# Two-layer vision kernel on eight cores: fills, norms, ScalarE's order and one side job per superstep moved

## The chip, the cores and the metric

The kernel runs as one program on the eight cores of a Trainium2 chip. Each core works on four of the 32 images and the cores do not talk to each other. The metric is the device time of the slowest core in microseconds (us). A core has five engines with queues of their own: TensorE (PE in the profile, its weight loads PEld), VectorE (DVE), ScalarE (ACT), GpSimd (POOL) and SyncE (SP), which issues most DMAs. They meet only at semaphores.

## What is computed

Both layers add a branch to x, after a group norm (32 groups of 6 channels over an image of 192x56x56, float32).

```python
# layer 0: context clusters, 8 heads of 32 channels, 2x2 folds of 28x28 pixels, 4 centres each
cn = centers / clip(norm(centers)); xn = xf / clip(norm(xf))
sim = sigmoid(beta + alpha * einsum('bmc,bnc->bmn', cn, xn))
mask = one_hot(argmax(sim, axis=1)); sim = sim * mask
agg = (einsum('bmn,bnc->bmc', sim, vf) + center_values) / (mask.sum(-1) + 1)
x = x + conv1x1(fold_back(einsum('bmn,bmc->bnc', sim, agg)), W2, b2)
# layer 1: 7x7 neighbourhood attention, 6 heads of 32 channels
attn = softmax(q . k at 49 offsets + bias_table); out = sum(attn * v at 49 offsets)
x = x + conv1x1(out, proj_w, proj_b)
```

## The kernel before, in words

**Supersteps.** Every engine runs the same loop over supersteps g. One image takes SS = 37 of them. The attention of an image works in 8-row bands and pairs of heads: each superstep takes two "duos" of up to two window columns. In superstep g TensorE makes the scores of step g (`scores`, L1156, into the psS banks), the attention products of step g-3 (`attend`, L1133) and the transposes of the probabilities of step g-2 (`turn`, L1167), and after those the side jobs of the superstep (`fill`). VectorE adds the bias mask and takes the maxima (`maxima`, L738), divides the probabilities (L972) and empties its side jobs. ScalarE takes the exponents of the first duo, copies the first turned duo (`copy_turned`, L591), and later the same for the second duo.

**Side jobs.** `plan` gives each superstep a list JOBS[g]: q, k and v projections of a band ("qk", L1008; "v", L1016), output projections ("proj", L1022), and the layer-0 work of the next image ("mean", "centres", "spread", "pixels", "feat" L1060, "tok" L1066, "sums" L1074 to L1082, "simT", "agg", "gout", "out0" L1109). So while image n attends, image n+1 is clustered beside it. A job is filled by TensorE into one of two PSUM banks (psX, by the job's number modulo 2) and emptied by VectorE or ScalarE (`emptier`). `fill` waits until the job two numbers earlier is emptied. All queues are in order.

**The first image** has nothing to hide behind: supersteps -37 to -1 hold its layer 0 alone. In it each group of four rows ("chunk", seven of them) is normalised into xtok by GpSimd (L534), TensorE makes cosines and features, ScalarE squares them, VectorE sums the squares (L916) and turns them with cosines into an argmax in four stages at the supersteps in COSINES, MINIMA, FIRSTS_OF and MASKS (for chunks 0 to 3 and 4 to 6). The norms of image 0 are inverted by a square root on ScalarE (L714) and a reciprocal on VectorE (L773); those of the other images by a power on GpSimd (L543). WARM lists supersteps of the first image after which TensorE multiplies the identity with itself some times (L1186), writing a bank that nothing reads then.

**ScalarE's order** in a superstep: exponents of duo 1 (L583), turned duo 1, those jobs that `early` names (the first of the list, until their costs pass 20), turned duo 2, exponents of duo 2, the other jobs.

**The start.** GpSimd fills constants, among them kpad (L512), VectorE the row of ones in both x buffers (L718, L982). TensorE waits for all of these (s_init, s_rows) before its first matmul (L1032), which gives the stand-in mean nshift (L834) that ScalarE's squares (L617) need.

## Time and profile before

| | before |
|---|---|
| median of 3 runs | 1033.7 us (1032.2 to 1034.35) |
| the profiled execution's own time | 1035.17 us |
| its span on the slowest core (core 4) | 1033.4 us |
| spans of the eight cores | 1017.7 to 1033.4 us |
| TensorE busy | 930.4 us, 90% of the span |
| VectorE, ScalarE, GpSimd busy | 674.5, 638.3, 204.8 us |
| granted TensorE clock, mean of the cores | 0.972 (core 4) to 0.990 (core 7) |
| share of the chain that ended last | PE 70%, ACT 12%, DVE 11%, issue 5% |

Busy time is what an engine worked; the chain that ended last is followed back from the last instruction to what released each. A granted clock of 1.00 is 2.4 GHz and 0.50 is 1.2 GHz, so a matmul takes about twice as long at 0.50. TensorE is busy nearly all the time, so what counts is where it is not, and where it works at the lower clock.

### The profile page before, as it was taken

The page shows a single profiled execution, that of the slowest core. Times are in us where ns is not written, and L with a number is a line of the kernel's source. Part 1 is how long each engine was busy: PE and PEld are TensorE (multiplying, and loading weights), DVE is VectorE, ACT ScalarE, POOL GpSimd, SP SyncE. Part 2 cuts the span into 40 slices and gives each one's busy share as a digit, 9 for nine tenths or more (in the row PEclk, how much of TensorE's full clock was granted, in tenths as well). Part 3 has the DMA queues.
Part 4 walks back from the last instruction along what each step waited for, and adds up shares of the span by engine and source line. Part 5 has one row for each costly group of instructions (what it writes and reads, how often), then busy time and mean ns, then how long its engine had stood idle before and what let it go on. Part 6 is the DMA issues. An engine that isn't in the chain of part 4 may idle for free.

```text
span 1033.4 us, 28130 instructions; the slowest of 8 cores (1017.7 to 1033.4 us)
## 1 busy us (share of the span) xinstructions
PE 930.4 (90%) x10810; PEld 620.9 (60%) x10810; DVE 674.5 (65%) x2209; ACT 638.3 (62%) x2065; POOL 204.8 (20%) x183
## 2 busy tenths in 40 slices
PE   0788898999989999999989999999998999999987
PEld 0556555666666666666666566666666575666654
DVE  5346567645677768655577768755586767566673
ACT  3142349555566769565655768755655776777784
POOL 3330000265620000245730000226640000000000
PEclk9997999999999999899999999899999999999998
DMA  7130031202104042203015041222013031122230
GB/s 178 25 91 18 1 74 38 53 17 63 44 16 95 28 103 55 57 7 78 16 37 102 15 98 46 52 39 52 8 45 69 15 77 34 46 59 56 59 66 28
DMA packets 58861, 53.15 MB, mean 51 GB/s; under 512 B 10196, under 2 KB 55960, under 8 KB 58728
## 3 DMA queue, kind: packets, MB, share of 16 engines
q1 hardware_dynamic: 57380, 50.64, 21.3%
q8 instruction: 87, 1.43, 0.6%
q10 hardware_dynamic: 1348, 0.71, 0.4%
q14 instruction: 46, 0.38, 0.1%
HBM read 31.11 MB, written 20.28 MB: 50 GB/s over the span
## 4 chain that ended last, share of the span: by engine, by line
PE 70%; ACT 12%; DVE 11%; issue 5%; DMA 1%; SPq 0%; POOL 0%; ACTq 0%; DVEq 0%; POOLq 0%
PE bank L1167 11%; PE bank L1060 9%; PE bank L1156 9%; PE bank L1022 9%; PE bank L1008 8%; PE bank L1133 7%; PE bank L1016 6%; PE bank L1109 5%; ACT prob L583 4%; ACT probT L591 3%; DVE msc L738 2%; PE bank L1186 2%; DVE prob L972 2%; DVE nrm L916 1%; ACT sq L617 1%
## 5 line engine op out<-in xcount | busy, mean ns | idle before, releaser
L583 ACT ACTIVATE prob<-msc,nmx 128x196 f32<-128x196 f32 x588 | 263.4, 452 | 207.2 <-PE bank L1167 134.1
L738 DVE CUSTOM_DVE_ANT_0 msc<-bank,bmask 128x196 f32<-128x196 f32 x588 | 177.0, 357 | 92.2 <-PE bank L1156 90.6
L591 ACT ACTIVATE probT<-bank 112x512 f32<-112x512 f32 (+1 forms) x296 | 166.4, 578 | 2.3 <-PE bank L1167 1.8
L1167 PE MATMUL bank<-id_s,prob 128*112 128x128 f32 x1176 | 163.1, 283 | 0.0
L972 DVE TENSOR_TENSOR prob<-prob,rden 128x784 f32<-128x784 f32 x148 | 144.4, 976 | 5.1
L1008 PE MATMUL bank<-xband,qk_s 96*128 96x448 f32 x336 | 143.9, 558 | 0.4 <-DVE kpad L807 0.4
L1156 PE MATMUL bank<-kpad,qwin 32*64 32x196 f32 x2352 | 134.9, 340 | 3.8 <-DVE nmx L738 3.1
L1167 PEld LDWEIGHTS bank<-id_s,prob 128*112 128x112 f32 x1176 | 126.5, 135 | 14.0 <-issue 0.8
L1060 PE MATMUL bank<-wq,xtok 97*112 97x288 f32 x448 | 125.9, 418 | 8.2 <-DVE xT L861 3.7
L543 POOL TENSOR_TENSOR nrm<-nrm,nhalf 112x16 f32<-112x16 f32 x42 | 120.8, 2891 | 34.4 <-DVE nrm L916 34.4
L1133 PE MATMUL bank<-probT,vring 112*32 112x64 f32 (+1 forms) x4704 | 107.5, 225 | 19.6 <-ACT probT L591 18.7
L1156 PEld LDWEIGHTS bank<-kpad,qwin 32*64 32x64 f32 x2352 | 75.5, 131 | 77.4 <-issue 60.6
L1133 PEld LDWEIGHTS bank<-probT,vring 112*32 112x32 f32 (+1 forms) x4704 | 76.9, 111 | 70.5 <-issue 37.1
L583 ACT ACTIVATION_READ_ACCUMULATOR prob<-msc,nmx 128x1 f32 x588 | 112.5, 191 | 0.0
L1060 PEld LDWEIGHTS bank<-wq,xtok 97*112 97x112 f32 x448 | 75.2, 179 | 47.0 <-DVE xT L861 8.0
L652 ACT ACTIVATE sq<-bank 112x256 f32<-112x256 f32 x112 | 42.7, 381 | 89.6 <-PE bank L1060 88.7
L1022 PE MATMUL bank<-ochan,pt_s 128*128 128x448 f32 x224 | 96.4, 556 | 1.6 <-ACT ochan L611 1.0
L817 DVE SCALAR_TENSOR_TENSOR xbuf<-bank,cols,xbuf 96x448 f32<-96x448 f32 x56 | 37.8, 679 | 88.9 <-PE bank L1022 88.9
L534 POOL TENSOR_SCALAR xtok<-xbuf,rstd,nmr 97x224 f32<-97x224 f32 (+1 forms) x112 | 62.9, 574 | 162.2 <-DVE xT L861 144.1
L523 POOL TENSOR_TENSOR rstd<-veps,half 96x2 f32<-96x2 f32 x8 | 5.6, 695 | 421.9 <-DVE veps L829 421.9
L617 ACT ACTIVATE sq<-xbuf,nshift 96x784 f32<-96x784 f32 x64 | 60.6, 946 | 41.9 <-DVE nshift L837 25.6
L1008 PEld LDWEIGHTS bank<-xband,qk_s 96*128 96x128 f32 x336 | 60.7, 195 | 39.7 <-issue 37.9
(134 smaller groups left out, 1040.0 us busy)
## 6 DMA issues: line engine op xcount, KB each, us to landing
vring<-value_map SPq DMA_DIRECT2D x256, 73.5 KB
value_map<-vst SPq DMA_DIRECT2D x56, 168.0 KB
out<-xbuf SPq DMA_DIRECT2D x56, 168.0 KB, 2.3
xbuf<-in_x SPq DMA_DIRECT2D x12, 672.0 KB, 5.9
xbuf<-in_x SPq DMA_DIRECT2D x4, 336.0 KB, 7.7
mask_scratch<-in_table SPq DMA_DIRECT2D x48, 1.5 KB
wq<-in_w1t ACTq DMA_DIRECT2D x2, 192.0 KB
mask_scratch<-bmask SPq DMA_DIRECT2D x1, 294.0 KB
```

The lines of the kernel that those rows point to most:

```text
L543: nc.gpsimd.tensor_tensor(q, q, nhalf[0:TOK, 0:1].broadcast_to([TOK, 16]), ALU.pow).then_inc(s_root.sem, 1)
L583: last = nc.scalar.activation(prob[:, n % PROBS, j, 0:NK], msc[:, n % SCORED, j, :], ACT.Exp, bias=nmx[:, n % SCORED, j:j + 1], scale=-1.0 ...
L591: nc.scalar.activation(probT[:, d % 2, 0:m], psT[d % 2][0:KA, 0:m], ACT.Copy).then_inc(s_trs.sem, 1)
L617: nc.scalar.activation(junk, xbuf[img % 2][0:HC, t, PIECE * k:PIECE * k + PIECE], ACT.Square, bias=nshift[:, t:t + 1], scale=1.0, accum_ou ...
L738: last = nc.vector.tensor_tensor_reduce(out=msc[:, n % SCORED, j, :], in0=psS[j][:, NK * (n % 2):NK * (n % 2) + NK], in1=bmask[:, pair, :] ...
L972: nc.vector.tensor_tensor(four, four, rden[:, :, None].broadcast_to([128, 4, NK]), ALU.mult).then_inc(s_norm.sem, 1)
L1008: last = mm(ps[:, 0:BAND], qk_s[:, t, 128 * k:128 * k + 128], xband[0:HC, (NBAND * img + b) % 2, t, :], start=(t == 0), stop=(t == 1))
L1022: last = mm(ps[:, 0:BAND], pt_s[:, e, HC * t:HC * t + 128], ochan[:, e, :], start=(e == 0), stop=(e == 1))
L1060: last = mm(ps[0:TOK, 0:D0 + HM], xtok[0:KP[t], c % 2, t, TOK * f:TOK * f + TOK], wq[0:KP[t], t, f // 2, HM * (f % 2):HM * (f % 2) + D0 + ...
L1133: last = mm(psO[0 if four else 1][q0:q0 + DH, 64 * c:64 * c + 64], vring[0:p, (STRIPS * img + ub + k) % VRING, c, v:v + DH], probT[0:p, d ...
L1156: last = mm(psS[j][64 * e:64 * e + 64, NK * (d % 2):NK * (d % 2) + NK], qwin[p0:p0 + DH, (NBAND * img + b) % 3, half, c, :], keys, start=T ...
L1167: last = mm_t(psT[d % 2][0:KA, 256 * j + 128 * k:256 * j + 128 * k + 128], prob[:, (STEPS * img + d) % PROBS, j, KA * k:KA * k + KA], id_s ...
```

## The change

In words, in the order of the program:

- **Start.** TensorE no longer waits for the fill of kpad nor for the ones of the second x buffer; GpSimd fills kpad last, VectorE fills the ones in superstep 12 of the first image. VectorE empties the first "shift" ahead of its next pixel sums. ScalarE does one small Square first.
- **First image.** VectorE normalises the chunks (the new `chunk`), after the centres' norms and after each "tok" pair; GpSimd inverts the token norms by its power, as in the other images, so the Sqrt, its two table loads and the reciprocal go. The argmax stages of chunks 0 to 3 come one superstep earlier (in all images). The identity matmuls are set anew: 12 between the shift and the mean, 4+8 ahead of "spread", and 8, 5, 7x5 and 3 inside "sums", each group behind a wait on the step of the chain before; 4, 9 and 12 after. Those after the spread and the pixels go.
- **All images.** "mean" 0 is last in its superstep rather than first, band 6 makes its queries 0 before its queries 2, and in the last image VectorE empties queries 0 of bands 2 to 6.
- **ScalarE's order.** `early` goes; the jobs that ScalarE empties are interleaved one by one with the second duo: job, turned duo 2, job, one exponent, job, the other exponent, the rest.
- **TensorE's order.** The first side job of a superstep (unless "mean" or "sums") is filled between scores and attention products.

```diff
@@ -82,16 +82,13 @@
 MEAN0, CENTRE, CHUNKS, SUMS, OUT, MEAN1, HEAD = 7, 8, 11, 26, 28, 32, 33
-COSINES, MINIMA, FIRSTS_OF, MASKS = (18, 23), (20, 24), (21, 25), (22, 25)
+COSINES, MINIMA, FIRSTS_OF, MASKS = (18, 23), (19, 24), (20, 25), (21, 25)
 ADDED, SQUARED = (1, 2, 3, MEAN0 - 1), (2, 3, 4, MEAN0 - 1)
 FEATS = SUMS - 5 - CHUNKS + 1
 BANDS = {2: (1, 4), 3: (5, 9), 4: (10, 14), 5: (15, 20), 6: (21, 25)}
-WARM = {-SS + CHUNKS - 2: 12, -SS + CHUNKS - 1: 8, -SS + SUMS - 4: 20, -SS + SUMS - 3: 20, -SS + SUMS - 2: 16,
-        -SS + SUMS: 6, -SS + OUT - 1: 12, -SS + MEAN1: 16}
-COST = {"qk": 15, "v": 13, "proj": 15, "feat": 10, "tok": 6, "out0": 10, "sums": 30, "simT": 7}
 def cluster_jobs(img):
...
     put(ADDED[0] + 1, 0, "shift", 0)
-    put(MEAN0, 0, "mean", 0)
+    put(MEAN0, 2, "mean", 0)
     put(CENTRE, 2, "centres")
...
             continue
-        for n, job in enumerate((("qk", b, 1), ("qk", b, 2), ("qk", b, 0), ("v", b, 0), ("v", b, 1))):
+        pairs = (0, 2) if b == NBAND - 1 else (2, 0)
+        for n, job in enumerate((("qk", b, 1), ("qk", b, pairs[0]), ("qk", b, pairs[1]), ("v", b, 0), ("v", b, 1))):
             put(lo + n * (hi - lo) // 4, *job)
...
     by = BY[job[0]]
+    if job[0] == "qk" and job[3] == 0 and job[1] == B - 1 and job[2] > 1:
+        return "dve"
     return by if isinstance(by, str) else by[job[3]]
...
+WARM = {-SS + MEAN0 - 2: 12, -SS + SUMS: 4, -SS + OUT - 1: 9, -SS + MEAN1: 12}
 ORDERED = [job for g in sorted(JOBS) for job in JOBS[g]]
 INDEX = {job: n for n, job in enumerate(ORDERED)}
...
-    cost, out = 0, []
-    for job in JOBS[g]:
-        cost += COST.get(job[0], 8)
-        if cost <= 20:
-            out.append(job)
-    return out
+def for_scalar(g):
+    return [job for job in JOBS[g] if emptier(job) == "act" or (job[0] == "qk" and job[3] == 2)]
...
-            nc.gpsimd.memset(kpad[:, :, :], 0.0).then_inc(s_init.sem, 1)
             nc.gpsimd.memset(FOLDS, 0.0).then_inc(s_folds.sem, 1)
             pool.wait_ge(s_folds.sem, 1)
             for f in range(4):
                 nc.gpsimd.memset(FOLDS[HM * f:HM * f + HM, f:f + 1], 1.0).then_inc(s_folds.sem, 1)
             pool.wait_ge(s_folds.sem, 5)
+            nc.gpsimd.memset(kpad[:, :, :], 0.0).then_inc(s_frames.sem, 1)
+            pool.wait_ge(s_frames.sem, 1)
             pool.wait_ge(s_init.sem, INITS)
-            pool.wait_ge(s_rows.sem, 5)
+            pool.wait_ge(s_rows.sem, 4)
             def inverse_std(img, g):
...
                 inverse_std(img, 0)
-                chunk(img, 0)
+                if img == 1:
+                    pool.wait_ge(s_rows.sem, 5)
+                if img:
+                    chunk(img, 0)
                 pool.wait_ge(s_cn2.sem, s_cn2.at(img, 1))
                 nc.gpsimd.tensor_tensor(rcn[:, :], cn2[:, :], nhalf[0:16, 0:HEADS0], ALU.pow).then_inc(s_crt.sem, 1)
-                chunk(img, 1)
+                if img:
+                    chunk(img, 1)
                 for c in range(2, TT):
-                    chunk(img, c)
                     if img:
-                        inverse_norms(img, c - 2)
-                if img:
-                    inverse_norms(img, TT - 2)
-                    inverse_norms(img, TT - 1)
+                        chunk(img, c)
+                    inverse_norms(img, c - 2)
+                inverse_norms(img, TT - 2)
+                inverse_norms(img, TT - 1)
                 inverse_std(img, 1)
...
+            nc.scalar.activation(sq[:, 0:1], ones[:, :], ACT.Square).then_inc(s_sq0.sem, 1)
+            act.wait_ge(s_sq0.sem, 1)
...
-            def exponents(img, d):
+            def exponent(img, d, j):
...
-                                                bias=nmx[:, n % SCORED, j:j + 1], scale=-1.0,
-                                                accum_out=den[:, n // 2 % 2, 2 * (n % 2) + j:2 * (n % 2) + j + 1])
-                last.then_inc(s_exp.sem, 1)
+                last = nc.scalar.activation(prob[:, n % PROBS, j, 0:NK], msc[:, n % SCORED, j, :], ACT.Exp,
+                                            bias=nmx[:, n % SCORED, j:j + 1], scale=-1.0,
+                                            accum_out=den[:, n // 2 % 2, 2 * (n % 2) + j:2 * (n % 2) + j + 1])
+                if j == len(DUOS[d]) - 1:
+                    last.then_inc(s_exp.sem, 1)
...
                             some = cosv[:, lo:hi, :].rearrange("p c n -> p (c n)")
                             nc.scalar.activation(some, some, ACT.Exp, bias=NBETA, scale=NA).then_inc(s_e.sem, 1)
-                for job in first:
-                    if emptier(job) == "act" or (job[0] == "qk" and job[3] == 2):
-                        empty(job)
+                for job in mine[0:1]:
+                    empty(job)
                 for img, d in turned[1:2]:
                     copy_turned(img, d)
+                for job in mine[1:2]:
+                    empty(job)
                 for img, d in now[1:2]:
-                    exponents(img, d)
-                for job in JOBS[g]:
-                    if job not in first and (emptier(job) == "act" or (job[0] == "qk" and job[3] == 2)):
-                        empty(job)
+                    exponent(img, d, 0)
+                for job in mine[2:3]:
+                    empty(job)
+                for img, d in now[1:2]:
+                    exponent(img, d, 1)
+                for job in mine[3:]:
+                    empty(job)
                 if g == -SS + SUMS:
...
                             squares(own, 2 * PIECES + 2 * n, [(n // 2, 2 * (n % 2))])
-                    for part, (lo, hi) in enumerate(PARTS):
-                        if own == 0 and k == COSINES[part] - 1:
-                            act.wait_ge(s_nd.sem, 2 * hi)
-                            nc.scalar.activation(nrm[:, 32 * lo:32 * hi], nrm[:, 32 * lo:32 * hi], ACT.Sqrt).then_inc(s_norms.sem, 1)
...
+            def chunk(c):
+                for t in range(2):
+                    for fh in range(2):
+                        src = rows(xbuf[0][0:KP[t], t, :])[:, FOLD * fh + TR * c:FOLD * fh + TR * c + TR, :]
+                        dst = xtok[0:KP[t], c % 2, t, 2 * TOK * fh:2 * TOK * fh + 2 * TOK]
+                        last = nc.vector.tensor_scalar(dst.rearrange("p (f r c) -> p f r c", f=2, r=TR),
+                                                       src.rearrange("p r (f c) -> p f r c", f=2),
+                                                       rstd[0:KP[t], 0, t:t + 1], nmr[0:KP[t], 0, t:t + 1], ALU.mult, ALU.add)
+                last.then_inc(s_xtok.sem, 1)
...
                 done = 7 * part
                 if stage == "cosines":
-                    if img:
-                        dve.wait_ge(s_root.sem, s_root.at(img - 1, 2 * hi))
-                    else:
-                        dve.wait_ge(s_norms.sem, part + 1)
-                        nc.vector.tensor_scalar(norms, norms, 1.0e-12, None, ALU.max).then_inc(s_inverse.sem, 1)
-                        dve.wait_ge(s_inverse.sem, 2 * part + 1)
-                        nc.vector.reciprocal(norms, norms).then_inc(s_inverse.sem, 1)
-                        dve.wait_ge(s_inverse.sem, 2 * part + 2)
+                    dve.wait_ge(s_root.sem, s_root.at(img, 2 * hi))
                     dve.wait_ge(s_emp["act"].sem, EMPTIED["feat", img, hi - 1, 3])
                     nc.vector.scalar_tensor_tensor(sims, wide(norms), 1.0e12, sims, ALU.min, ALU.mult).then_inc(s_z.sem, 1)
...
                     b = job[2]
-                    if job[3] == 1:
+                    if job[3] == 0:
+                        windows = ps[:, 0:BAND].rearrange("p (r n c) -> p n r c", n=NBAND, c=QB)
+                        dst = qwin[:, (NBAND * img + b) % 3, 0, :, :].rearrange("p n (r c) -> p n r c", c=QB)
...
                         .then_inc(done, 1)
+                    if img == 0 and h == 1 and c + 2 < TT:
+                        chunk(c + 2)
                 elif kind == "sums":
...
                         .then_inc(s_cn2.sem, 1)
+                    if img == 0:
+                        chunk(0)
+                        chunk(1)
...
             for g in range(-SS, END):
+                if g == -SS + HEAD:
+                    dve.wait_ge(s_frames.sem, 1)
...
                     maxima(img, d)
-                for job in JOBS[g]:
-                    if job[0] == "mean":
-                        empty(job)
+                urgent = [job for job in JOBS[g] if job[0] == "mean" and job[2] == 1 or job[0] == "shift" and job[2] == 0]
+                for job in urgent:
+                    empty(job)
                 for img, d in duos(g - 1)[1:2]:
...
                 for job in JOBS[g]:
-                    if emptier(job) == "dve" and job[0] != "mean":
+                    if emptier(job) == "dve" and job not in urgent:
                         empty(job)
                 if lay:
                     after_jobs(*lay)
-                if g == -SS + 1:
+                if g == -SS + CHUNKS + 1:
                     nc.vector.memset(xbuf[1][HC:HC + 1, 0, :], 1.0).then_inc(s_rows.sem, 1)
                 if g == -SS + COSINES[0]:
...
             mm, mm_t = nc.tensor.matmul, nc.tensor.transpose
+            def warm(n):
+                for _ in range(n):
+                    mm_t(psS[0][:, 0:128], id_s[:, :], id_s[:, :])
...
                 elif kind == "spread":
+                    if img == 0:
+                        pe.wait_ge(s_csq.sem, 1)
+                        warm(4)
+                        pe.wait_ge(s_cn2.sem, 1)
+                        warm(8)
                     pe.wait_ge(s_cunit.sem, s_cunit.at(img, 1))
                     for m in range(2):
...
                     if img == 0:
+                        pe.wait_ge(s_nd.sem, 2 * TT)
+                        warm(8)
+                        pe.wait_ge(s_root.sem, 2 * TT)
+                        warm(5)
+                        pe.wait_ge(s_e.sem, 2)
+                        for step in range(8, 15):
+                            warm(5)
+                            pe.wait_ge(s_chain.sem, step)
+                        warm(3)
                         pe.wait_ge(s_rest.sem, 16 * len(RESTS))
...
             pe.wait_ge(s_init.sem, INITS)
-            pe.wait_ge(s_rows.sem, 5)
+            pe.wait_ge(s_rows.sem, 4)
             for g in range(-SS, END):
                 if duos(g):
                     scores(*divmod(g, SS))
+                ahead = [job for job in JOBS[g][0:1] if job[0] not in ("mean", "sums")]
+                for job in ahead:
+                    fill(job)
                 if duos(g - ATTEND):
                     attend(*divmod(g - ATTEND, SS))
                 if duos(g - TURN):
                     turn(*divmod(g - TURN, SS))
-                for job in JOBS[g]:
+                for job in JOBS[g][len(ahead):]:
                     fill(job)
                 if g in WARM:
-                    for _ in range(WARM[g]):
-                        mm_t(psS[0][:, 0:128], id_s[:, :], id_s[:, :])
+                    warm(WARM[g])
 # ---- launch: eight cores, B images each; the weights go to every core ----
```

The first piece of the program on VectorE (L899 before and L920 now are the pixel sums, L834 and L853 the emptying of the shift, L982 the ones of the second buffer), before:

```order
L723 MEMSET nmr 1x4
L899 TENSOR_REDUCE psums<-xbuf 96x4 x2
L982 MEMSET xbuf 1x3136
L899 TENSOR_REDUCE psums<-xbuf 96x4 x2
L834 TENSOR_SCALAR nshift<-bank 96x2
L899 TENSOR_REDUCE psums<-xbuf 96x4 x4
L750 TENSOR_REDUCE ssum<-psums 96x2
```

and now:

```order
L734 MEMSET nmr 1x4
L920 TENSOR_REDUCE psums<-xbuf 96x4 x2
L853 TENSOR_SCALAR nshift<-bank 96x2
L920 TENSOR_REDUCE psums<-xbuf 96x4 x6
L772 TENSOR_REDUCE ssum<-psums 96x2
```

The fill has left this place and nshift has moved ahead of the second pair of sums.

TensorE at supersteps 6, 7 and 8 of an image that attends (L1156/L1201 scores, L1133/L1178 attention, L1167/L1212 transposes, L1008/L1039 a qk job, L1025 and L1027/L1056 and L1058 the mean, L1016/L1047 a v job), before:

```order
L1156 MATMUL bank<-kpad,qwin 64x196 x8
L1133 MATMUL bank<-probT,vring 32x64 x16
L1167 MATMUL bank<-id_s,prob 112x128 x8
L1025 MATMUL bank<-ssum,g_s 96x2
L1027 MATMUL bank<-ssq,g_s 96x8
L1008 MATMUL bank<-xband,qk_s 128x448 x2
L1156 MATMUL bank<-kpad,qwin 64x196 x8
L1133 MATMUL bank<-probT,vring 32x64 x16
L1167 MATMUL bank<-id_s,prob 112x128 x8
L1016 MATMUL bank<-vt_s,xband 112x192 x4
```

and now:

```order
L1201 MATMUL bank<-kpad,qwin 64x196 x8
L1039 MATMUL bank<-xband,qk_s 128x448 x2
L1178 MATMUL bank<-probT,vring 32x64 x16
L1212 MATMUL bank<-id_s,prob 112x128 x8
L1056 MATMUL bank<-ssum,g_s 96x2
L1058 MATMUL bank<-ssq,g_s 96x8
L1201 MATMUL bank<-kpad,qwin 64x196 x8
L1047 MATMUL bank<-vt_s,xband 112x192 x4
L1178 MATMUL bank<-probT,vring 32x64 x16
L1212 MATMUL bank<-id_s,prob 112x128 x8
```

The qk and the v job stand in front of the attention, and the mean has come behind everything else of its superstep.

ScalarE at superstep 12 of such an image (L591/L600 a turned duo, L583/L591 exponents, L636/L645 the queries, L652 and L654/L661 and L663 two "feat" jobs), before:

```order
L583 ACTIVATE prob,den<-msc,nmx 128x196 x2
L591 ACTIVATE probT<-bank 112x512 x2
L583 ACTIVATE prob,den<-msc,nmx 128x196 x2
L636 ACTIVATE qwin<-bank,derived 128x448
L652 ACTIVATE sq<-bank 112x256
L654 ACTIVATE cosv<-bank 112x32
L652 ACTIVATE sq<-bank 112x256
L654 ACTIVATE cosv<-bank 112x32
```

and now:

```order
L591 ACTIVATE prob,den<-msc,nmx 128x196 x2
L600 ACTIVATE probT<-bank 112x512
L645 ACTIVATE qwin<-bank,derived 128x448
L600 ACTIVATE probT<-bank 112x512
L661 ACTIVATE sq<-bank 112x256
L663 ACTIVATE cosv<-bank 112x32
L591 ACTIVATE prob,den<-msc,nmx 128x196
L661 ACTIVATE sq<-bank 112x256
L663 ACTIVATE cosv<-bank 112x32
```

The second turned duo now waits behind the emptying of the queries, and the second pair of exponents behind two jobs.

## Rows read from the trace of the kernel before

**Rows 1.** Spans and mean granted clock of the slowest and the fastest core.
```profile
core 4: 1033.4 us, clock 0.972
core 7: 1017.7 us, clock 0.990
```

**Rows 2.** Stretches of the slowest core: busy us (instructions) of each engine, clock, DMA.
```profile
core 4: us, PE busy (x) PEld busy (x) DVE busy (x) ACT busy (x) POOL busy (x), PEclk, DMA share, GB/s
71.00:84.00 13.00, 10.67 (x40) 7.00 (x39) 6.55 (x12) 5.77 (x17) 0.87 (x2) 0.74 0.66 162
95.00:111.00 16.00, 14.82 (x160) 10.77 (x161) 5.18 (x14) 0.02 (x1) 0.00 (x0) 0.70 0.00 1
130.00:1033.00 903.00, 845.13 (x10326) 560.66 (x10325) 609.41 (x2060) 599.98 (x1966) 177.18 (x135) 0.98 0.22 50
```

**Rows 3.** Timeline of the start: start us, us, engine, line, operation, idle before.
```profile
10.64 2.67 DVE L982 MEMSET xbuf<- 1x3136 f32 x1 [0.71 <-issue]
...
13.57 0.45 PE L1032 MATMUL bank<-psums,g_s 96*96 96x2 f32 x2 [13.57 <-DVE xbuf L982]
...
15.10 0.15 DVE L834 TENSOR_SCALAR nshift<-bank 96x2 f32<-96x2 f32 x1
...
16.61 0.95 ACT L617 ACTIVATE sq<-xbuf,nshift 96x784 f32<-96x784 f32 x1
...
25.16 0.19 ACT L617 ACTIVATION_READ_ACCUMULATOR sq<-xbuf,nshift 96x1 f32 x1
```

**Rows 4.** Loads: of the identity (issued at 1.20), of the four x groups (to 2.2).
```profile
DMA to landing us min/median/max: 9.3/9.3/9.3
...
DMA to landing us min/median/max: 7.3/11.5/14.6
```

**Rows 5.** Timeline of the first image's centres, spread and pixels.
```profile
32.37 1.63 POOL L549 TENSOR_TENSOR rcn<-cn,nhalf 16x8 f32<-16x8 f32 x1 [2.51 <-DVE cn L930]
...
34.88 2.82 PE L1186 MATMUL bank<-id_s 128*128 128x128 f32 x12
...
34.99 0.74 DVE L849 TENSOR_TENSOR cbd<-bank,cmask_s 128x16 f32<-128x16 f32 x8 [0.55 <-PE bank L1047]
...
37.50 1.45 PE L1052 MATMUL bank<-cbd,w1n_s 128*97 128x64 f32 x8
```

**Rows 6.** Timeline: first squared norms, the stall at 71 us, the last argmax.
```profile
42.83 0.69 DVE L916 TENSOR_REDUCE nrm<-sq 112x16 f32<-112x512 f32 x1 [3.23 <-ACT cosv L654]
...
73.55 1.84 PE L1060 MATMUL bank<-wq,xtok 97*112 97x288 f32 x4 [2.11 <-ACT cosv L654]
...
88.76 0.56 DVE L776 SCALAR_TENSOR_TENSOR cosv<-nrm,cosv 112x384 f32<-112x384 f32 x1
...
94.08 0.56 DVE L796 TENSOR_TENSOR cosv<-xtok,nrm 112x384 f32<-112x384 f32 x1
```

**Rows 7.** Timeline of an attending image: GpSimd's power beside VectorE's band normalisation.
```profile
226.14 5.75 POOL L543 TENSOR_TENSOR nrm<-nrm,nhalf 112x16 f32<-112x16 f32 x2
230.65 0.92 DVE L727 TENSOR_SCALAR xband<-xbuf,rstd,nmr 97x448 f32<-97x448 f32 x2
```

**Rows 8.** Chain that ended last: the sums of images 0 and 1.
```profile
95.83 4.64 PE bank L1078 x54
...
313.71 2.41 PE bank L1078 x54
```

**Rows 9.** Timeline of TensorE at superstep 7 of image 1 and after.
```profile
415.44 0.49 PE L1027 MATMUL bank<-ssq,g_s 96*96 96x8 f32 x2 [1.34 <-ACT sq L617]
415.78 3.33 PE L1008 MATMUL bank<-xband,qk_s 96*128 96x448 f32 x4
419.05 1.58 PE L1156 MATMUL bank<-kpad,qwin 32*64 32x196 f32 x16
```

**Rows 10.** Timeline of TensorE at superstep 24 of image 0's attention.
```profile
298.93 0.43 PE L1133 MATMUL bank<-probT,vring 112*32 112x64 f32 x16 [1.33 <-ACT probT L591]
```

**Rows 11.** Timeline of TensorE: a qk job in an undisturbed superstep.
```profile
611.37 1.67 PE L1008 MATMUL bank<-xband,qk_s 96*128 96x448 f32 x4
```

20 lines of the change are left out of this document (11 added, 9 removed).

## The prediction, made before the changed kernel ran

> **What bounds the kernel now.** The page comes first: TensorE is busy 930 of 1033 us, no other engine over two thirds. The spans and clocks of the cores come next: core 4 ends 15.7 us after core 7 and has the lower mean clock [rows 1]. The same program runs on both, so most of that difference is time at TensorE's lower level (1.2 instead of 2.4 GHz). Then the stretches: from 130 us on TensorE is busy 845 of 903 us [rows 2]. Only 58 us there are idle, beside what the clock takes. Ahead of 130 us lies the first image, where 1033 - 903 = 130 us pass and TensorE works only 85 of them, partly slowly: the clock is 0.74 from 71 to 84 us and 0.70 from 95 to 111 us [rows 2]. So there are two accounts: the latency of the first image, and in the rest the few waits of TensorE with the lower clock behind them. The timelines of both say which wait ends last.
>
> **The start.** TensorE's first matmul runs at 13.57 us, right behind the 2.67 us fill of the second buffer's ones, which ended at 13.31; nshift comes at 15.10 only, as it stands behind another pair of sums, and the first square at 16.61 behind a table load [rows 3]. The eight squares end at 25.35, and that ends the stage. With the fill gone the identity is the last to arrive: 1.20 + 9.3 = 10.5 us [rows 4]. The matmul's 0.45 and some 0.2 of handing over give nshift at 11.2 and, the table being loaded by then, squares from 11.4. They take as long as now, 25.35 - 16.61 = 8.7, so they end at 20.1. The last x group lands at 2.2 + 14.6 = 16.8 [rows 4], before the last two squares and the last sums need it. Gain 5.2. If x came 2 us later the gain would be 3.5.
>
> **Centres to pixels.** The pixels wait for cbd, ready at 34.99 + 0.74 = 35.7, but the matmuls start at 37.50, behind twelve identity matmuls of 2.82 [rows 5]. Those go: -1.7. The eight behind the pixels go too, about 0.5 of which stood ahead of the first feature matmul. New on VectorE are two chunks (8 instructions of 224 columns) between the centres' norms and their scaling. No such instruction is in the trace. One of 448 columns takes 0.92 / 2 = 0.46 [rows 7], so half as many columns cost between 0.23 and 0.46. I take 0.3, nearer the lower end because the work is per column. That is 2.4 us, of which GpSimd's 1.63 [rows 5] covers all but 0.8 us. Net gain of the part 1.7 - 0.8 + 0.5 = 1.4, and between 0.2 and 2.0 with the two ends of that price (8 x 0.46 or 8 x 0.23, less 1.63).
>
> **Chunks to the argmax.** GpSimd's power now runs in the first image, 14 times. Two take 5.75 [rows 7], so 14 take 40.3 us and GpSimd has hardly a pause. The first squared norms are ready at 42.83 + 0.69 = 43.5 [rows 6]; less 5.2 and 1.4 that is 36.9. The powers end at 77.2. From there the chain is the one of before, from the last cosines (88.76) to the end of the last product (94.08 + 0.56 = 94.6) [rows 6]: 5.9 us. The sums start at about 83.2 instead of 94.8, -11.6 since the start of the program, or 5.0 beyond the first two parts. What this part removes is the stall at 71 to 73.5 us, where TensorE waited 2.11 for ScalarE [rows 6], which was loading the tables of Sqrt and Exp, and the low clock after it (13 x 0.26 = 3.4 us [rows 2]). VectorE gets five more chunks (1.2 us each) and the 2.67 us fill; it worked about half of this time, so I cost them at nothing. If that cover fails, its sums of squares come up to 2.7 late once: +2.7.
>
> The Trainium skill, SBUF — State Buffer, section "SBUF: two separate sides", says that VectorE in a two-port mode and GpSimd lock each other out for whole instructions. By it a chunk on VectorE could wait for a whole power, up to 2.9 us each time and some 14 us in all, where the sum has nothing. The trace has the pair: a power runs from 226.14 to 231.89, and beside it two band normalisations of the same kind take 0.92 together [rows 7], which shows no lock. Hence it is a rival, not part of the sum.
>
> **Sums to the first attention.** The 54 matmuls of the sums take 4.64 in image 0 and 2.41 in image 1 [rows 8], the clock being 0.70 there [rows 2]. The new identity matmuls keep TensorE at work during the chain. If the clock holds, 2.2 are saved. If it is low when they begin, it is otherwise: the twelve behind the spread, which followed a long idle time, took 2.82 / 12 = 0.235 each [rows 5]. The 38 behind the last exponent would take 8.9 us at that pace, and the chain they stand beside lasts 4.6, so the sums would start up to 4.3 later. I take -2.2, with +2 as the other end. Fewer identity matmuls ahead of the first band: -1. First image in all: -5.2 - 1.4 - 5.0 - 2.2 - 1.0 = -14.8.
>
> **Superstep 7.** TensorE waits 1.34 for the squares ahead of the mean's second matmul, the clock falls, and the qk job behind it takes 3.33 instead of 1.67, the scores 1.58, of which half is lost [rows 9, 11]: 1.34 + 1.66 + 0.79 = 3.8. Now the qk job stands ahead, the mean comes 1.5 us later, and the squares (415.4) are done then. Three images: -11.4. On a core whose clock held anyway it is -4.
>
> **Supersteps 22 to 24.** TensorE waits 1.33 for the second turned duo [rows 10]. It was late since VectorE's maxima came late, behind masks of the argmax that now stand one superstep earlier. Between 0 and 1.33 plus as much again for the clock behind it; I take 2 per image: -6.
>
> **The side job ahead.** Where TensorE waits for turned probabilities the job fills the wait. But the distance from a transposition to the next attention stays the same in a row of one-job supersteps: what came behind the transposes comes before the attention. So only uneven ones gain, and I take -2. Against it, a job so early can find its input late: in the last image a band's normalisation ends about 0.9 us after the scores, three times, and "pixels", "agg" and "out0" follow their forerunners with only the scores between: about 0.4 each, nine times. Together +6, of which the shorter queue behind takes back a third: +4. ScalarE's order costs between -0.2 and +0.2 in each of 111 supersteps, by the half-microsecond a 196-column exponent moves; taken as 0. Loop in all: -11.4 - 6 - 2 + 4 = -15.4.
>
> **Sum.** 1035.17 - 14.8 - 15.4 = 1005.0. The profiled execution was 1.5 above the median of the runs shown, so the forecast for the median is 1003.5 us. Its own range: the start's 2, the cover's 2.7, the warm chain's 4 and the loop's 6 either way, not all at once: 994 to 1013.
>
> **Rivals.**
> - *Only the first image pays.* The jobs ahead and ScalarE's order take back what the loop gains: each late copy stops the in-order TensorE. For it: the loop is 94% busy already [rows 2]. Against it: the wait of superstep 7 has one cause, and it moves. 1033.7 - 14.8 = 1019.
> - *The clock doesn't follow.* The idle goes but the low stretches stay or turn up elsewhere: without the 2.2, the 3.4 (of the 5.0) and 3 x 2.45 in superstep 7, and without half of the 6, 16 us fewer: 1019 as well. For it: core 7 with few low stretches still spans 1017.7.
> - *The lock.* Five chunks in the run of powers wait up to 2.9 each, 14 us in all: 1017. It is the skill's rule of above; the trace speaks against it.
> - *More than forecast.* The job ahead covers most of what TensorE waits in the loop: another 12 of the 58 idle us: 991.
> - *Slower.* One mechanism: the job ahead needs one of two banks, and the job two numbers before was filled just one score block earlier; TensorE stands ahead of the attention until VectorE or ScalarE has emptied it, the transposes come late, ScalarE's exponents wait for them, and the next emptying is late again. At 0.45 us in each of some 90 supersteps with jobs this is 40 us, and 1003.5 + 40 = 1043; it decides from 0.34 on. Against it: VectorE and ScalarE have a third of the loop free [rows 2].
>
> **Chances.** Forecast 0.60, only the first image 0.14, clock 0.09, lock 0.03, more 0.09, slower 0.05. The range of 8 in 10 reaches from 991 to 1019. Differences within 0.2% (2 us) can't be told from none. Faster 0.93, same 0.02, slower 0.05.
>
> **What would show it.** The first matmul near 10.6 us and the last square near 20; the pixels near 31.4; an unbroken row of 14 powers on GpSimd that ends near 77; the sums near 83 with 54 matmuls in 2.4 us; no PE wait for squares in superstep 7 and a qk job of 1.67 there; a period of the attending images of 234 us or less. The forecast is wrong if TensorE waits at its first job of a superstep for a bank more than 0.3 us on average, or if powers and chunks stretch each other.

## The result: 4.7% slower, where 3% faster was forecast

The changed kernel takes 1082.07 us, the median of 4 runs (1080.99 to 1082.96). The kernel before, in the same comparison, takes 1032.95 us (1032.2 to 1034.35). The ratio is 1.0473, with a 95% interval of 1.0455 to 1.0492. The forecast was 1003.5. Executions in which the cores of one die ran slower as a whole, or that lie over 1.5% above the kernel's fastest, are left out of the medians here and below.

| | before | after |
|---|---|---|
| span of the slowest core | 1033.4 (core 4) | 1080.6 (core 3) |
| spans of the eight cores | 1017.7 to 1033.4 | 1071.2 to 1080.6 |
| TensorE, VectorE, ScalarE busy | 930.4, 674.5, 638.3 | 963.9, 683.6, 628.8 |
| first scores of image 0 | 139.0 | 138.1 |
| two attending images beside a clustering one (core 4 before, core 3 after) | 238.9, 239.0 | 251.7, 255.9 |

From the page of the profiled execution after: the granted clock in 40 slices, and the costliest group with the idle time before it and what ended that.

```profile
PEclk9988898999899999999899899899999989999999
...
L591 ACT ACTIVATE prob<-msc,nmx 128x196 f32<-128x196 f32 x588 | 264.5, 453 | 278.0 <-PE bank L1212 258.1
```

The windows of after, to be set beside [rows 2] (from, to, length; busy time with instruction count of PE, PEld, DVE, ACT, POOL; granted clock; DMA share; GB/s):

```profile
13.00:31.00 18.00, 6.44 (x24) 4.03 (x24) 10.20 (x35) 5.76 (x12) 4.10 (x2) 1.00 0.55 139
31.00:95.00 64.00, 52.19 (x224) 37.29 (x225) 36.04 (x72) 14.67 (x60) 40.26 (x14) 0.87 0.20 44
95.00:111.00 16.00, 13.94 (x168) 9.26 (x166) 6.73 (x19) 2.08 (x4) 0.00 (x0) 1.00 0.00 1
111.00:130.00 19.00, 15.70 (x55) 9.70 (x55) 9.77 (x36) 6.74 (x14) 0.69 (x1) 0.82 0.00 1
130.00:1080.00 950.00, 872.52 (x10320) 561.50 (x10319) 612.38 (x2065) 595.50 (x1960) 177.06 (x135) 0.97 0.20 47
```

The start and the sums gained, the chunks in between lost most of it again, and the loop behind 130 us took 950 us instead of 903. ScalarE's exponents (L591) wait 258.1 us for the transposes of TensorE (L1212); before it was 134.1, as this row of ScalarE's waits in the kernel before has it (what waits, for what; us in total, times, the longest).

```profile
ACT prob L583 <- PE bank L1167: 134.1, 89, 4.1
```

**Where the loop lost.** A superstep begins with its scores, so the distances between scores can be laid side by side. Most of them repeat within 0.02 us from kernel to kernel where nothing was changed, and this makes the table below sharp. Each number is the sum over the superstep's three or four occurrences, in us:

| superstep | after - before | what the trace shows there |
|---|---|---|
| 33 | +12.4 | the v job ahead waits for the band normalisation |
| 20 | +9.4 | VectorE has the minima ahead of maxima and of a copy for which TensorE waits |
| 19, 14, 13, 2, 18 | +7.2, +3.8, +2.9, +2.6, +2.3 | third jobs wait for their bank, at times with the lower clock behind |
| 8 | +4.5 | the lower clock behind the wait of superstep 7 |
| 0, 21, 31, 34, 36 and others | +0.2 each time | no wait: a full matmul job now stands between two groups of small matmuls |
| 4, 28 | +2.0, +1.5 | not followed up |
| 7 | -5.9 | forecast -11.4 |
| 24, 23 | -5.9, -3.2 | forecast -6 |

Superstep 33 of the second image, after. The first column is the start, the second the busy time, and the brackets hold the wait ahead of the row and what ended it:

```profile
608.54 0.90 PE L1201 MATMUL bank<-kpad,qwin 32*64 32x196 f32 x16
611.58 2.87 PE L1047 MATMUL bank<-vt_s,xband 97*112 97x192 f32 x8 [2.14 <-DVE xband L738]
614.38 1.08 PE L1178 MATMUL bank<-probT,vring 112*32 112x64 f32 x32
615.39 1.96 PE L1212 MATMUL bank<-id_s,prob 128*112 128x128 f32 x8
617.14 1.96 PE L1047 MATMUL bank<-vt_s,xband 97*112 97x192 f32 x8
```

The eight v matmuls take 1.47 us elsewhere. Here the wait of 2.14 is followed by the lower clock: 2.87, 1.08 where the attention products take 0.66, and 1.96 where the transposes take 1.09.

### The profile page after: what moved, and what is told of

It reads as the page before. It is cut to its first block, busy times and chain, and to the rows that moved or that the text cites. A ratio compares the mean times of both kernels' runs of the same rounds, so it can differ in the third digit from the quotient of the medians.

```text
span 1080.6 us, 28400 instructions; the slowest of 8 cores (1071.2 to 1080.6 us)
## 1 busy us (share of the span) xinstructions
PE 963.9 (89%) x10800; PEld 624.5 (58%) x10800; DVE 683.6 (63%) x2238; ACT 628.8 (58%) x2055; POOL 231.6 (21%) x169
## 4 chain that ended last, share of the span: by engine, by line
PE 66%; DVE 14%; ACT 12%; issue 5%; DMA 1%; POOL 1%; SPq 1%; ACTq 0%; DVEq 0%; POOLq 0%
PE bank L1212 11%; PE bank L1096 11%; PE bank L1039 8%; PE bank L1053 7%; PE bank L1201 7%; PE bank L1178 7%; PE bank L1047 5%; PE bank L1154 4%; ACT probT L600 3%; ACT prob L591 3%; DVE prob L998 2%; DVE msc L760 2%; DVE nrm L937 1%; ACT sq L626 1%; DVE psums L920 1%
## 5 line engine op out<-in xcount | busy, mean ns | idle before, releaser
L591 ACT ACTIVATE prob<-msc,nmx 128x196 f32<-128x196 f32 x588 | 264.5, 453 | 278.0 <-PE bank L1212 258.1
L543 POOL TENSOR_TENSOR nrm<-nrm,nhalf 112x16 f32<-112x16 f32 x56 | 161.5, 2900 | 70.9 <-DVE nrm L937 70.9
L600 ACT ACTIVATE probT<-bank 112x512 f32<-112x512 f32 (+1 forms) x296 | 168.1, 580 | 2.4 <-PE bank L1212 1.8
L1212 PE MATMUL bank<-id_s,prob 128*112 128x128 f32 x1176 | 165.0, 285 | 0.0
L1096 PE MATMUL bank<-wq,xtok 97*112 97x288 f32 x448 | 137.2, 447 | 23.9 <-DVE xT L880 13.7
L1039 PE MATMUL bank<-xband,qk_s 96*128 96x448 f32 x336 | 143.6, 551 | 5.5 <-DVE xband L738 2.6
L1201 PE MATMUL bank<-kpad,qwin 32*64 32x196 f32 x2352 | 135.2, 341 | 2.4 <-DVE nmx L760 1.6
L1212 PEld LDWEIGHTS bank<-id_s,prob 128*112 128x112 f32 x1176 | 128.3, 137 | 14.0 <-issue 1.2
L1096 PEld LDWEIGHTS bank<-wq,xtok 97*112 97x112 f32 x448 | 79.3, 190 | 74.5 <-ACT cosv L663 21.9
L1178 PEld LDWEIGHTS bank<-probT,vring 112*32 112x32 f32 (+1 forms) x4704 | 77.4, 112 | 77.5 <-issue 55.2
L1178 PE MATMUL bank<-probT,vring 112*32 112x64 f32 (+1 forms) x4704 | 105.3, 227 | 10.1 <-ACT probT L600 8.2
L591 ACT ACTIVATION_READ_ACCUMULATOR prob<-msc,nmx 128x1 f32 x588 | 113.0, 192 | 0.0
L1201 PEld LDWEIGHTS bank<-kpad,qwin 32*64 32x64 f32 x2352 | 75.4, 131 | 61.8 <-issue 48.3
L1047 PE MATMUL bank<-vt_s,xband 97*112 97x192 f32 x448 | 94.1, 358 | 9.4 <-DVE xband L738 7.6
L661 ACT ACTIVATE sq<-bank 112x256 f32<-112x256 f32 x112 | 42.7, 381 | 95.7 <-PE bank L1096 90.5
L1047 PEld LDWEIGHTS bank<-vt_s,xband 97*112 97x112 f32 x448 | 78.9, 194 | 19.5 <-issue 13.6
L1039 PEld LDWEIGHTS bank<-xband,qk_s 96*128 96x128 f32 x336 | 57.3, 189 | 51.0 <-issue 42.5
```

What stands on the lines that cost most here:

```text
L543: nc.gpsimd.tensor_tensor(q, q, nhalf[0:TOK, 0:1].broadcast_to([TOK, 16]), ALU.pow).then_inc(s_root.sem, 1)
L591: last = nc.scalar.activation(prob[:, n % PROBS, j, 0:NK], msc[:, n % SCORED, j, :], ACT.Exp, bias=nmx[:, n % SCORED, j:j + 1], scale=-1.0 ...
L600: nc.scalar.activation(probT[:, d % 2, 0:m], psT[d % 2][0:KA, 0:m], ACT.Copy).then_inc(s_trs.sem, 1)
L1039: last = mm(ps[:, 0:BAND], qk_s[:, t, 128 * k:128 * k + 128], xband[0:HC, (NBAND * img + b) % 2, t, :], start=(t == 0), stop=(t == 1))
L1047: last = mm(ps[0:TOK, o:o + C], xband[0:KP[t], (NBAND * img + b) % 2, t, q:q + TOK], vt_s[0:KP[t], t, :], start=(t == 0), stop=(t == 1))
L1096: last = mm(ps[0:TOK, 0:D0 + HM], xtok[0:KP[t], c % 2, t, TOK * f:TOK * f + TOK], wq[0:KP[t], t, f // 2, HM * (f % 2):HM * (f % 2) + D0 + ...
```

## The experiments

Fifteen more kernels ran. All are compared with the kernel before on the same chip, so ratios can be set side by side.

| run | median us | ratio, 95% interval |
|---|---|---|
| after | 1082.1 | 1.0473 [1.0455, 1.0492] |
| e1: nothing ahead | 1021.8 | 0.9894 [0.9879, 0.9909] |
| e2: before, with the job ahead alone | 1094.7 | 1.0689 [1.0631, 1.0746] |
| e3: job between attention and transposes | 1108.3 | 1.0736 [1.0712, 1.0760] |
| e4: nothing ahead in superstep 33 | 1067.1 | 1.0345 [1.0320, 1.0369] |
| e5: e1, old stage times | 1003.7 | 0.9718 [0.9702, 0.9734] |
| e6: e1, only the masks early | 1006.5 | 0.9742 [0.9723, 0.9760] |
| e7: e1, fill moved, clock kept | 1019.1 | 0.9864 [0.9844, 0.9884] |
| e8: e1, old order of ScalarE | 1028.9 | 0.9962 [0.9950, 0.9974] |
| e9: e5, old order of band 6's queries | 1011.0 | 0.9789 [0.9773, 0.9806] |
| e10: e5 with e7's edits | 1002.2 | 0.9705 [0.9678, 0.9732] |
| e11: e5 with identity matmuls | 1015.3 | one run |
| e12: e4 with six probability buffers | 1036.3 | 1.0042 [1.0026, 1.0057] |
| e13: e10 with six buffers | 992.5 | 0.9621 [0.9602, 0.9640] |
| e14: e5, job ahead but in 33, six buffers | 1019.0 | 0.9878 [0.9861, 0.9896] |
| e15: e13, job ahead in three supersteps | 991.9 | 0.9614 [0.9598, 0.9631] |

### Is it the job ahead? (e1, e2)

```diff
-                ahead = [job for job in JOBS[g][0:1] if job[0] not in ("mean", "sums")]
+                ahead = []
```

> The changed kernel, but no side job stands ahead of the attention products: all come after the transposes, as before. Theory A (the job ahead costs the loop its time: a late band normalisation in superstep 33, two more changes between small and full matmuls in each superstep with such a job, arrays of supersteps 8, 19 and 20 made worse): the whole time falls by 45 to 65 us, to 1017 to 1037. Superstep 33 gives back 12 us over three images, the other supersteps about 0.2 each. Rival B (ScalarE's new order, which puts turned duo 2 and the exponents behind jobs, is what costs): it stays at 1065 to 1082.

Measured: 1021.8 us, 60.3 less than after. Theory A holds: the job ahead alone turns a gain of 1% into a loss of 5%. Superstep 33 is back at 5.90 in all three images, and those without a wait lose their 0.2.

e2 is the counterpart: the kernel before with those lines of the change alone.

> The kernel before with one thing alone: the first side job of a superstep (unless mean or sums) is filled between scores and attention products. Theory A: 1033 + 35 to 50 = 1068 to 1083 us, with the v job of superstep 33 late for the band normalisation as in the changed kernel. Rival B: 1031 to 1040.

Measured: 1091.0 and 1098.4 us. That is 1.056 and 1.064 times the kernel before, and the ratio in the table, 1.069, lies above both, so the size of the loss is less certain than its interval says; it is more than expected in any case. Supersteps 11, 13, 14 and 16 to 19 grow by 36 us over the four images, where they grow by 24 in after against e1. The late job seems to hurt more with ScalarE's old order, but the two pairs differ in other edits too. The v job of superstep 33 costs 1.5 a time here, 3.1 to 4.7 in after.

### What in it costs? (e3, e4, e12, e11)

```diff
-... if job[0] not in ("mean", "sums")]
+... if job[0] not in ("mean", "sums") and g % SS != HEAD]
```

> The changed kernel, with nothing ahead in superstep 33 alone, where the v projection of band 0 waits for the band normalisation. Theory A: the 12.4 us that superstep 33 lost over three images come back, less up to 2 for the transposes: 1069 to 1073 us. Rival: the wait moves to the same job behind the transposes and only half comes back: 1074 to 1079.

Measured: 1067.1, 15.0 less. In the trace superstep 33 takes 5.90 as before, so the whole 12.4 came back there, and 34 and 35 are unchanged, so the wait did not move behind the transposes. Elsewhere supersteps 8, 14 and 20 differ by up to 2.1 either way.

e3 places the job between attention products and transposes.

```diff
-                for job in ahead:
-                    fill(job)
                 if duos(g - ATTEND):
                     attend(*divmod(g - ATTEND, SS))
+                for job in ahead:
+                    fill(job)
```

> The changed kernel, with the job ahead moved to between attention products and transposes (scores, attention, job, transposes). The number of changes between small and full matmuls is then again one more pair only than before, while the transposes stay as late as in the changed kernel. If the changes between small and full matmuls carry the 0.2 us a superstep, nothing is gained here on them and superstep 33 alone improves by some microseconds: 1065 to 1078. If the cost is that the attention's results come late (divisions, output columns and what hangs on them), this is 1030 to 1045. If it is that the transposes come late, it stays within 5 us of the changed kernel, 1077 to 1087.

Measured: 1108, 26 more than after; none of the three ranges. The expectation also miscounted: scores, attention, job, transposes changes between small and full matmuls as often as the kernel before. The trace separates two effects. Superstep 36, without waits, takes 5.43 before, 5.63 in after, 5.49 here: 0.14 of the 0.20 comes from the full job between two groups of small matmuls. But supersteps 7, 23, 24 and 19 grow by 6.7, 5.5, 14.9 and 3.1 over all images against after. The transposes are no later than in after. It is the attention that is early again, and it needs the probabilities turned in the superstep before. TensorE's waits for these, after first and e3 second:

```profile
PE bank L1178 <- ACT probT L600: 8.2, 16, 1.2
```

```profile
PE bank L1178 <- ACT probT L600: 47.2, 72, 1.7
```

In e1 this wait is 20.0. So late transposes cost much when the attention does not move with them, and the job ahead does cover this wait, as the forecast said. What after itself loses by late transposes lies elsewhere.

Who waits for them there is shown by superstep 18 of the first image after. First TensorE, then ScalarE:

```profile
258.12 1.23 PE L1096 MATMUL bank<-wq,xtok 97*112 97x288 f32 x4
259.27 0.66 PE L1178 MATMUL bank<-probT,vring 112*32 112x64 f32 x32
259.87 1.09 PE L1212 MATMUL bank<-id_s,prob 128*112 128x128 f32 x8
260.79 1.47 PE L1047 MATMUL bank<-vt_s,xband 97*112 97x192 f32 x8
263.25 0.29 PE L1102 MATMUL bank<-id_s,xtok 97*112 97x97 f32 x1 [0.99 <-ACT cosv L663]
...
260.61 0.46 ACT L591 ACTIVATE prob<-msc,nmx 128x196 f32<-128x196 f32 x1 [2.74 <-PE bank L1212]
...
262.73 0.39 ACT L661 ACTIVATE sq<-bank 112x256 f32<-112x256 f32 x1
263.01 0.19 ACT L663 ACTIVATE cosv<-bank 112x32 f32<-112x32 f32 x1
```

The feature job ahead (L1096) is done at 259.35. ScalarE could empty it at once, but its queue is in order, and in front of it stands an exponent that needs a probability buffer, which the transposes at 259.87 set free. So the job is emptied at 262.73 to 263.2, and the tok job (L1102), which needs the same bank, waits 0.99. In e1 the same transposes start 1.4 us after the scores rather than 2.6, and the tok job does not wait. e12 takes away what makes the exponent wait: six buffers instead of four, on e4.

```diff
-PROBS, SCORED = 4, 3
+PROBS, SCORED = 6, 3
-        den = sb("den", [128, 2, 4])
+        den = sb("den", [128, 3, 4])
...
```

The lines left out index the third part of `den` and put seven small tensors of the layer-0 work into unused parts of the squares' buffer, to make room; what that does by itself was not run.

> The kernel with the job ahead except in superstep 33 (1067.1 us), with six buffers of probabilities instead of four, so that an exponent waits for the transposes of three supersteps before rather than two (some small tensors share space with the squares for it). Theory: the job ahead delays the transposes, ScalarE's exponents wait for these (258 us in the changed kernel, 134 in the one before), its queue is late as a whole, and the tok and qk jobs two numbers later wait for their bank; with the exponents free, supersteps 8, 13, 14, 18 and 19 give back 15 to 25 us, while the 0.2 us in the others stay: 1042 to 1052. Rival: what is late is the division's chain on VectorE or the turned probabilities, and nothing comes back: 1064 to 1070.

Measured: 1036.3, 30.7 less than e4, more than the theory asked. ScalarE's waits, e4 first and e12 second (what waits, for what; us in total, times, the longest):

```profile
ACT prob L591 <- PE bank L1212: 242.8, 124, 6.1
```

```profile
ACT prob L593 <- DVE nmx L762: 128.7, 83, 3.6
ACT probT L602 <- PE bank L1214: 69.8, 89, 2.6
```

The exponents' wait for the transposes is gone, and what ScalarE waits for now costs less. Not all of the 30.7 was a cost of the job ahead: with nothing ahead the same buffers bring 7.5 on the profiled executions of e10 and e13 and 9.7 on their medians. Superstep 18 takes 7.38 instead of 8.3 to 9.1, superstep 19 7.45 instead of 8.4 to 11.5, superstep 14 9.37 instead of 9.9 to 12.5.

e11 measures the changes between small and full matmuls by themselves. It adds one full matmul to each superstep of e5, in two places:

```diff
                 for d in (2 * step, 2 * step + 1):
+                    if img == 1 + (d % 2 == 0):
+                        mm_t(psS[0][:, 2 * NK:2 * NK + KA], id_s[0:KA, :], id_s[0:KA, 0:KA])
```

> The kernel with nothing ahead and the old stage times, with one full-size identity matmul (112 rows, into an unused part of a scores bank) added to each superstep of two images: in the second image between the two duos of scores (two more changes between small and full matmuls), in the third ahead of the first duo (behind the side jobs, which are full as well: no more changes, but in supersteps without jobs). Theory: the changes cost by themselves: the supersteps without any wait grow by 0.20 to 0.30 us in the second image and by 0.08 to 0.12 in the third. Rival (a change costs nothing; the 0.2 us of a job ahead are another wait): both grow by 0.08 to 0.12.

Measured: superstep 0 takes 5.45 without it, 5.85 with it between the duos (second image) and 5.54 with it ahead of both (third). Superstep 19: 7.25, 7.66, 7.35; superstep 21: 6.24, 6.65, 6.34. So the matmul costs 0.10 and the two more changes 0.31. A superstep of the second image, then the place of the third:

```profile
377.68 0.56 PE L1203 MATMUL bank<-kpad,qwin 32*64 32x196 f32 x8
378.17 0.32 PE L1198 MATMUL bank<-id_s 112*128 112x112 f32 x1
378.42 0.57 PE L1203 MATMUL bank<-kpad,qwin 32*64 32x196 f32 x8
378.91 0.92 PE L1178 MATMUL bank<-probT,vring 112*32 112x64 f32 x32
...
609.31 0.26 PE L1198 MATMUL bank<-id_s 112*128 112x112 f32 x1
609.50 0.90 PE L1203 MATMUL bank<-kpad,qwin 32*64 32x196 f32 x16
610.33 0.66 PE L1178 MATMUL bank<-probT,vring 112*32 112x64 f32 x32
```

The sixteen scores in one piece begin 0.83 ahead of the next group; in two pieces with the stranger between them it is 1.23. The Trainium skill, TensorEngine Tiling (Array Packing), section "Key Properties", says that changing the tiling mode drains TensorE. The rows give the shapes: 32 x 64 for scores, 112 x 32 for attention, nearly the full array for jobs and transposes. If every change of shape is such a change, a superstep before has three, e3 three, after four and e11's second image five. The trace agrees: against the kernel before, superstep 36 takes 0.06 more in e3 and 0.20 more in after, and e11's two more cost 0.31, so one is worth 0.15 to 0.20.

### The stages of the argmax (e5, e6)

e1 had no job ahead and still 13.4 us in superstep 20, where the kernel before has 9.65. VectorE and then TensorE of e1 around it:

```profile
267.59 0.68 DVE L794 TENSOR_REDUCE nrm<-cosv 112x128 f32<-112x512 f32 x1
...
269.29 0.95 DVE L800 RECIPROCAL nrm<-nrm 112x128 f32<-112x128 f32 x1
270.16 0.30 DVE L760 CUSTOM_DVE_ANT_0 msc<-bank,bmask 128x196 f32<-128x196 f32 x1
...
273.52 0.55 DVE L880 COPY xT<-bank 112x386 f32<-112x386 f32 x1
...
269.69 1.48 PE L1047 MATMUL bank<-vt_s,xband 97*112 97x192 f32 x8
274.12 1.97 PE L1096 MATMUL bank<-wq,xtok 97*112 97x288 f32 x4 [2.95 <-DVE xT L880]
275.88 2.66 PE L1053 MATMUL bank<-ochan,pt_s 128*128 128x448 f32 x4
```

The minima stage (L794 to L800, 2.6 us) was moved to the end of superstep 19. It runs from 267.6 to 270.2, so the maxima of superstep 20 wait although their scores are there at 267.9. Divisions, reduction and the copy xT follow, and TensorE waits 2.95 for that copy. Behind it the four L1096 take 1.97 instead of 1.14 and the projection 2.66 instead of 1.67. e5 restores the old times:

```diff
-COSINES, MINIMA, FIRSTS_OF, MASKS = (18, 23), (19, 24), (20, 25), (21, 25)
+COSINES, MINIMA, FIRSTS_OF, MASKS = (18, 23), (20, 24), (21, 25), (22, 25)
```

> The changed kernel with nothing ahead of the attention, and the argmax stages of chunks 0 to 3 back at supersteps 20, 21 and 22. Theory: the minima, put a superstep earlier, are what stands on VectorE between the scores and the maxima of superstep 20, so TensorE waits 2.9 us for VectorE's copy xT and runs at the low clock behind it. Undone, superstep 20 gives back 4 us per image (12), the first image 3 to 6, and supersteps 23 and 24 lose again what the early masks brought (9 over three images): 1009 to 1016 against 1021.8. Rival: the 13.4 us of superstep 20 come from ScalarE's order, and nothing comes back there: 1024 to 1030.

Measured: 1003.7, 18.1 less than e1 and better than expected: superstep 20 is back at 9.65, the first scores come at 134.8 instead of 139.2 (the same minima held up the same copy at 76 us), and supersteps 23 and 24 stay short, 4.49 and 6.17. So the early masks were not what shortened them.

e6 keeps the masks early, the minima late:

```diff
+COSINES, MINIMA, FIRSTS_OF, MASKS = (18, 23), (20, 24), (20, 25), (21, 25)
```

> As the one with the old stage times, but only the minima stay at superstep 20, with the first-of-equals stage behind them in 20 and the masks in 21. Theory: superstep 20 falls to 9.7 and supersteps 23 and 24 stay at 4.5 and 6.1, so all of the early masks' gain is kept: 1003 to 1009. Rival: the longer row on VectorE at the end of 20 delays the maxima of 21 and gives half of it back: 1009 to 1015.

Measured: 1006.5, in the theory's range, but not for its reason, since e5 without early masks is 2.8 faster. Supersteps 23 and 24 gain nothing over e5, and superstep 21 takes 7.59 instead of 6.24 in each of three images: the longer row on VectorE is now ahead of the maxima there, as the rival had it.

### What shortened supersteps 23 and 24, and ScalarE's order (e9, e8)

```diff
-        pairs = (0, 2) if b == NBAND - 1 else (2, 0)
+        pairs = (2, 0)
```

> The kernel with nothing ahead and the old stage times (1003.7 us), and band 6 makes its queries 2 before its queries 0 again. Supersteps 23 and 24 are 3.1 us per image shorter than in the kernel before with the masks early or not, and with either order of ScalarE, so what shortened them is neither. Theory: it is the order of band 6's queries: supersteps 23 and 24 go back to about 5.1 and 8.4, 1012 to 1014 us. Rival: it is something else of the change, and nothing moves: 1003 to 1005.

Measured: 1011.0, 7.3 more. Superstep 23 goes from 4.49 to 5.14 and superstep 24 from 6.17 to 8.42, 6.81 and 6.81. In superstep 24 the wait of [rows 10] is back in all three images, but the lower clock behind it in the first only. The attention and the transposes in the first image, then in the second:

```profile
289.51 0.60 PE L1178 MATMUL bank<-probT,vring 112*32 112x64 f32 x16 [1.33 <-ACT probT L600]
290.04 1.96 PE L1212 MATMUL bank<-id_s,prob 128*112 128x128 f32 x8
...
523.63 0.43 PE L1178 MATMUL bank<-probT,vring 112*32 112x64 f32 x16 [1.33 <-ACT probT L600]
523.99 1.08 PE L1212 MATMUL bank<-id_s,prob 128*112 128x128 f32 x8
```

So the order of band 6's queries is what took that wait away, nearly as large as expected. That edit was not in the sum at all.

e8 puts ScalarE's loop back on e1:

```diff
-                for job in mine[0:1]:
+                for job in first:   # those that early(g) names
                     empty(job)
...
                     exponent(img, d, 0)
-                for job in mine[2:3]:
-                    empty(job)
-                for img, d in now[1:2]:
                     exponent(img, d, 1)
```

> The changed kernel with nothing ahead, and ScalarE's order as before (exponents of duo 2 in one piece behind turned duo 2, the jobs by their costs). My prediction took the new order for nothing: 1019 to 1024. Rival: it is worth something, because the first job is emptied ahead of turned duo 2 in every case: 1024 to 1032. Second rival: it costs, since supersteps 3 and 4 grew by 0.9 and 1.5 with nothing else changed there: 1015 to 1019.

Measured: 1028.9, 7.1 more than e1; the rival holds. The new order gives 2.5 us over three images in superstep 18 (8.01 to 7.17 each), 0.5 to 0.9 in each of 11 to 14, 16 and 17, 1.0 in superstep 8, and takes 1.8 in superstep 3.

### The first image (e7, e10)

```diff
-                if g == -SS + CHUNKS + 1:
+                if g == -SS + CHUNKS - 1:
-WARM = {-SS + MEAN0 - 2: 12,
+WARM = {-SS + MEAN0 - 2: 12, -SS + CHUNKS - 2: 4, -SS + CHUNKS - 1: 8,
```

> The changed kernel with nothing ahead, and two edits in the first image: VectorE's 2.67 us fill of the ones stands behind the pixels (superstep 10) rather than behind the token copies of superstep 12, and identity matmuls stand again behind the spread (4) and the pixels (8). Theory: the 16 feature matmuls at 34 us run in 4.1 instead of 6.4 and those at 48.7 in 4.15 instead of 5.83, without the wait of 1.0 before them; the sums begin 3 to 5 us earlier: 1017 to 1019. Rival: GpSimd's powers bind from there on and the sums begin within 1 us of where they were: 1021 to 1023.

Feature matmuls of the first chunk, after, and then of e7:

```profile
33.45 6.29 PE L1096 MATMUL bank<-wq,xtok 97*112 97x288 f32 x16 [0.80 <-DVE wq L876]
41.49 4.15 PE L1096 MATMUL bank<-wq,xtok 97*112 97x288 f32 x16 [0.64 <-DVE xT L880]
```

```profile
32.22 1.04 PE L1023 MATMUL bank<-id_s 128*128 128x128 f32 x8
33.18 4.12 PE L1096 MATMUL bank<-wq,xtok 97*112 97x288 f32 x16
```

Measured: the first sums start at 90.3 instead of 96.5 (core 4 of both) and the first scores at 133.0 instead of 139.2, even more than the theory had. Yet the time falls by 2.7 only, to 1019.1. Part of the rest is that the earlier start meets the values: in superstep 8 TensorE waits 1.42 for the DMA of the value ring. Where the remainder went was not followed up.

e10 makes the same two edits in e5.

> The kernel with nothing ahead and the old stage times (1003.7 us), with VectorE's fill of the ones behind the pixels and identity matmuls behind the spread (4) and the pixels (8). Those two edits let the feature matmuls of the first image run at the full clock and moved the sums 5 to 6 us earlier on the profiled core, of which the median kept 2.3. Theory: with the minima late nothing stands in between, and 4 to 6 us come back: 998 to 1000. Rival: the powers of GpSimd bind, and the first scores come less than 2 us earlier: 1002 to 1004.

Measured: 1000.0, 1002.2 and 1004.9. The profiled one, 1000.0, has its first scores at 130.4 (core 0), 4.4 earlier than in e5. The intervals of e10 and e5 overlap ([0.9678, 0.9732] and [0.9702, 0.9734]), so the whole time doesn't tell them apart; the earlier first scores are seen in the trace only.

### Does a job ahead pay without its costs? (e13, e14, e15)

e13 is e10 with the buffers of e12; e14 is e5 with the buffers of e12 and the job ahead as in e4; e15 is e13 with this:

```diff
-                ahead = []
+                ahead = JOBS[g][0:1] if g >= 0 and g % SS in (23, 24, 27) else []
```

> Nothing ahead, the old stage times, the first image with the fill moved and identity matmuls behind spread and pixels (profiled at 1000.0 us), and six probability buffers. Theory: with nothing ahead the exponents' wait for the transposes is harmless in most supersteps, so six buffers bring 0 to 3 us: 997 to 1001. Rival: they free superstep 7 to 24 as with the job ahead: below 994.

Measured: 992.5, below the theory's range and inside the rival's, though not for its reason: supersteps 7 and 24 stay as they were. More than half of the gain over e10's profiled 1000.0 lies in the last image (155.0 instead of 159.5 from its first to its last scores), which has no clustering beside it; there supersteps 9, 14, 19, 27, 28, 30, 33 and 34 shorten by 0.4 to 0.9 each. In the others only 13, 18 and 33 do, by 0.1 to 0.5.

> The job ahead in all supersteps but 33, the old stage times, six probability buffers. Against 1003.7 us with nothing ahead and four buffers: two more changes between small and full matmuls in some 95 supersteps at 0.2 = +19, less what the job gains in supersteps 3, 23, 24 and 27 (about 2.2 per image, 7) and plus superstep 4 and 28 (1.7 per image, 5): 1015 to 1022. Rival: without the waits the job ahead pays, as the forecast had it: 1003 or less.

Measured: 1019.0, in the theory's range. With 33 excluded, the exponents free and the stages late, it is still 15 us above e5, and 26.5 above the kernel with six buffers and nothing ahead. That one, e13, has e7's edits as well, worth 4.1 of it on the profiled cores (first scores 130.2 against 134.3). The other 22 are supersteps: 4, 8 and 28 take 8.9 more, 3, 23, 24 and 27 give back 6.5, and all others together take 20.1, near the expected 19 for the changes of array shape.

> As the one with six buffers and nothing ahead, with the first job ahead in supersteps 23, 24 and 27 alone, where the full job ahead was shorter by 0.35, 0.74 and 0.24 us. Theory: 3 x 1.3 = 4 us less than that kernel. Rival: the gain there came from the jobs ahead in the supersteps before, and it is 0 to 1.

Measured: 991.9, 0.6 less than e13, with intervals that overlap. The number is the rival's; its reason is not. The three supersteps do shorten as forecast (24 from 6.17 to 5.44, 23 from 4.49 to 4.14, 27 from 4.82 to 4.58), but superstep 8 of the first image takes 8.49 instead of 6.18 on the profiled core, behind a wait of 1.75 for the DMA of the value ring. So the local gain is shown and its worth in the whole is not. With e13, from which it can't be told apart, it is the fastest kernel of the study, 3.9% faster than before and 8.3% faster than the changed one.

## Why the prediction was wrong, step by step

The difference of 49 us splits as the runs have it (the parts of the first item were measured each on another base; they add up to 53 to 59 of its 60.3): the job ahead +60.3 (after to e1), the early stages +18.1 (e1 to e5), everything else -29.3 (e5 against 1033.0).

- **The side job ahead: -2 and +4 forecast, +60.3 measured.** This is the step that failed. It looked for late inputs in the last image only (three band normalisations, which did cost 1.1 each, 0.9 forecast) and missed the one in superstep 33 of every other image, 12 to 15 us (e4). It did not count that scores and attention products are small matmuls and a job a full one (e14: some 20). And it took the later transposes as neutral, as "what came behind the transposes comes before the attention"; but ScalarE's exponents wait for the transposes, and jobs for ScalarE (e12: 31, less the 7.5 to 9.7 that six buffers bring with nothing ahead as well).
- **The rival "slower"** named that chain (transposes late, exponents wait, the next emptying late) with a price of 40 us, and got a chance of 0.05. The wait stands mostly not at the job ahead, as it said, but two jobs later: TensorE's waits at L1096 and L1102 for ScalarE's cosv grow from 2.0 (e1) to 14.2. The argument set against it ("a third of the loop free") was the wrong one. Of the 303 us that ScalarE idled behind 130 us, 134.1 were already a wait for the transposes.
- **Supersteps 22 to 24: -6 forecast, -8.3 measured (22 alone +0.8), for another reason.** The masks a superstep earlier gave nothing (e5, e6). What shortened 23 and 24 was the order of band 6's queries (e9).
- **The early stages as a cost were not in the sum.** The forecast looked at what the masks leave and not at what the minima meet: +18.1 (e5).
- **ScalarE's order: 0 forecast, -7.1 measured** (e8).
- **Superstep 7: -11.4 forecast.** Without the job ahead it is -10.0 (e1: 4.83 each instead of 8.17), so this step held; of the 3.8 a time, 0.79 for the scores should have been 1.58 - 0.90 = 0.68. In after it is -5.9, and superstep 8 gives 4.5 of that back. The mean's second matmul waits again, since ScalarE's squares stand behind late transposes. The last rows are superstep 8 of the first image, where the v matmuls and the transposes take 2.90 and 1.84 instead of 1.47 and 1.09:

```profile
429.63 0.33 PE L1058 MATMUL bank<-ssq,g_s 96*96 96x8 f32 x2 [1.35 <-ACT sq L626]
...
177.31 0.34 PE L1058 MATMUL bank<-ssq,g_s 96*96 96x8 f32 x2 [1.34 <-ACT sq L626]
177.58 1.41 PE L1201 MATMUL bank<-kpad,qwin 32*64 32x196 f32 x16
179.19 2.90 PE L1047 MATMUL bank<-vt_s,xband 97*112 97x192 f32 x8 [0.20 <-ACT qwin L645]
...
183.04 1.84 PE L1212 MATMUL bank<-id_s,prob 128*112 128x128 f32 x8
```

  The wait of [rows 9] is there unchanged, now at the end of superstep 7. Superstep 8 behind it takes 8.47, 6.33 and 8.98 in the three images: the lower clock follows in the first and third, not in the second. With six buffers superstep 7 takes 5.30 instead of 6.24 (e12). The step assumed that a mean put 1.5 us later would find the squares done; the transposes ahead of the squares moved later as well.
- **The start: -5.2 forecast, -6.3 measured.** The first matmul starts at 9.55 rather than 13.57, the mean's last at 19.10 rather than 25.40.
- **Centres to pixels: -1.4 forecast, -0.4 measured.** The power of the centres' norms took 3.40 instead of 1.63 beside VectorE's chunks.
- **Chunks to argmax: -5.0 forecast, +7.3 measured.** The row of 14 powers was to be unbroken and end at 77. It broke four times:

```profile
38.90 5.77 POOL L543 TENSOR_TENSOR nrm<-nrm,nhalf 112x16 f32<-112x16 f32 x2 [9.60 <-DVE nrm L937]
47.30 20.13 POOL L543 TENSOR_TENSOR nrm<-nrm,nhalf 112x16 f32<-112x16 f32 x7 [2.63 <-DVE nrm L937]
68.96 2.89 POOL L543 TENSOR_TENSOR nrm<-nrm,nhalf 112x16 f32<-112x16 f32 x1 [1.53 <-DVE nrm L937]
74.91 8.61 POOL L543 TENSOR_TENSOR nrm<-nrm,nhalf 112x16 f32<-112x16 f32 x3 [3.06 <-DVE nrm L937]
85.75 2.89 POOL L543 TENSOR_TENSOR nrm<-nrm,nhalf 112x16 f32<-112x16 f32 x1 [2.23 <-DVE nrm L937]
```

  The breaks are waits for VectorE's sums of squares, and these waited for the features. They began at the low clock, since the twenty identity matmuls behind spread and pixels were gone (6.29 instead of 4.06), were stopped by the fill of 2.67 and by the minima. Of the price "+2.7 once" for a failing cover, the clock behind each stop was left out: e5 and e7 get back 4.4 and 6.2 us.
- **Sums: -2.2 forecast, -2.2 measured** (56 matmuls in 2.49 instead of 4.73). But fewer identity matmuls ahead of the first band cost 2 instead of gaining 1 (from the mean's last matmul to the first scores): the 32 v matmuls there take 7.99 instead of 5.65, and the clock of 111 to 130 us is 0.82.
- **The lock** did not show: four chunks on VectorE take 1.30 at 48.07, in the midst of GpSimd's seven powers of 2.88 each, and 1.31 at 41.82. By the rule of the Trainium skill, SBUF — State Buffer, section "SBUF: two separate sides", they would wait for whole powers if they ran in a two-port mode; by these rows they don't wait, and whether they run in that mode no run shows. (The row in [rows 7] is two powers, not one as the prediction read it.) Whether the centres' power, 3.40 instead of 1.63, is the same thing the other way round wasn't tried.

The nearness of e5 (1003.7) to the forecast (1003.5) is chance. It has neither the job ahead nor the early stages, and its gain comes in part from edits that the sum had at nothing.

## What to carry to other kernels

- An engine with idle time is not a free engine. Ask what its idle time waits for: if it is the very instruction that the change delays, its whole queue comes later, and the delay shows at whoever needs its next result.
- A list of what must be ready for a moved instruction is to be made for every iteration in which it moves, and where instructions of different array shapes alternate, count the changes.
- Where iterations repeat to 0.02 us, the distances between one marker per iteration, laid beside those of another kernel, find each effect by its place; then undo one part at a time.

## What the runs showed of the hardware

- Going from matmuls on one part of TensorE's array to matmuls of another shape cost 0.15 to 0.20 us, without any wait in the trace: two more such changes 0.31 (e11: 5.85 against 5.54), one more 0.20 (superstep 36: 5.63 against 5.43). It appears as longer busy time of the neighbours.
- The stretch behind a wait of 1.3 to 3 us often ran at the lower clock: 2.87 for 1.47 (superstep 33, wait 2.14), 1.97 for 1.14 and 2.66 for 1.67 (superstep 20 of e1, wait 2.95), 2.90 for 1.47 (superstep 8, wait 1.34). It is not certain: the same wait of 1.33 at the same place is followed by transposes of 1.96 in one image and of 1.08 in the next (e9). In after, superstep 20 takes 14.64 behind a wait of 2.81 and 11.77 behind two of 2.82.
- Starting the first image's attention 6 us earlier was in part paid back, once, by a wait of 1.42 (e7; 1.75 in e15) for a transfer from DRAM.
